# A flag for each block in place of one wait for all record scatters, ahead of the first expert's loads

### What does this kernel compute?

```python
def _L0_ffn_ref(x, router_w, router_b, expert_up, expert_down):
    x_flat = x.reshape(-1, D)                      # 4096 rows of 128
    logits = x_flat @ router_w + router_b
    probs = jax.nn.softmax(logits, axis=-1)
    top_w, top_idx = jax.lax.top_k(probs, TOP_K)   # 2 of 8
    comb = jnp.sum(top_w[..., None] * jax.nn.one_hot(top_idx, E, dtype=x.dtype), axis=1)
    output = jnp.zeros_like(x_flat)
    for e in range(E):
        h = jax.nn.gelu(x_flat @ expert_up[e].T, approximate=False)
        out_e = h @ expert_down[e].T
        output = output + comb[:, e:e + 1] * out_e
    return output.reshape(B, S, D)
x = x + jnp.tanh(g_xattn[0]) * _L0_xattn_ref(_layernorm(x), ctx_1024, ctx_1024, ...)
x = x + jnp.tanh(g_ffn[0]) * _L0_ffn_ref(_layernorm(x), ...)
```

### Which lines change?

The wait of the first expert's loads for the odd chunks' scatters falls to the count that leaves out the last chunk. VectorE compares the end of each possible block (384, 768, ...) with the first expert's next place before the last chunk is placed, and stores 1 where the end is greater (`block_late`). SyncE reads this flag ahead of each load of the first expert and adds it to the wait. The second expert's loads wait for all scatters. The padding of the first expert alone stands ahead of the first load; the second's stands behind the first expert's loads. The three scatters of `pad_rec` to `halves` stand ahead of the last chunk's record scatters on GpSimd. One small DMA of `pad_rec` to the last record raises `pads_in[0]` early, and four small tiles move into an unused part of `w_raw`.

```diff
--- before.py
+++ after.py
@@ -60,9 +60,11 @@
 CHUNK_STEPS = 8
 BODY_STEPS = 82
 SENT0 = 16
+ODD_SENT_FIRST = 16 * 2 * CH * (NC // 2 - 1)
+PAD_PRIMED = 16
 ADDED0 = 16
 SMALL = 16 * 8
-CONSTS = 11
+CONSTS = 12
 FIRST, LAST = 2, NB + 2
 PADDED_AHEAD = 2
 QSCALE = float(HD) ** -0.5
@@ -188,10 +190,13 @@
         places = sb("places", [P, 2, 2, CH], I32)
         pad_rec = sb("pad_rec", [P, PARTS, REC])
         count = sb("count", [1, NE])
-        end_at = sb("end_at", [1, NE], I32)
-        turns_i = sb("turns_i", [1, NE], I32)
-        turns = sb("turns", [1, NE], I32)
-        parts_i = sb("parts_i", [1, NE], I32)
+        block_ends = sb("block_ends", [1, MOST_TURNS])
+        late_row = w_raw[:].rearrange("p a b -> p (a b)")[0:1, PARTS * REC:4 * P]
+        end_at = late_row[:, 0:0 + NE].bitcast(I32)
+        turns_i = late_row[:, NE:NE + NE].bitcast(I32)
+        turns = late_row[:, NE + NE:NE + NE + NE].bitcast(I32)
+        parts_i = late_row[:, NE + NE + NE:NE + NE + NE + NE].bitcast(I32)
+        block_late = late_row[:, NE + NE + NE + NE:NE + NE + NE + NE + MOST_TURNS].bitcast(I32)
         blk = w_raw[:].rearrange("p a b -> p (a b)")[:, 0:PARTS * REC].rearrange("p (a c) -> p a c", a=PARTS)
         blkT = sb("blkT", [P, 2, TRIO], F32R)
         meta_next = sb("meta_next", [P, PARTS, NE + 2])
@@ -269,14 +274,15 @@
             sp.dma_start(down_raw[:, :, :], down.rearrange("e d f -> d e f")).then_inc(exp_in, 16)
 
             sp.wait_ge(const_ok, CONSTS)
+            sp.dma_start(rec[NE * ROOM - 1:NE * ROOM, :], pad_rec[0:1, 0, :]).then_inc(pads_in[0], PAD_PRIMED)
             sp.wait_ge(turns_ok, 1)
 
             def pad_expert(e):
                 at = sp.value_load(end_at[0:1, e:e + 1], min_val=e * ROOM, max_val=e * ROOM + ROWS)
                 sp.dma_start(rec[bass.ds(at, TRIO), :].rearrange("(h p) c -> p h c", p=P), pad_rec[:]).then_inc(pads_in[e], 16)
 
-            for e in range(PADDED_AHEAD):
-                pad_expert(e)
+            sp.wait_ge(pads_in[0], PAD_PRIMED)
+            pad_expert(0)
 
             def load_block(at):
                 sp.dma_start(blk[:], rec[bass.ds(at, TRIO), :].rearrange("(h p) c -> p h c", p=P)).then_inc(blk_in, 16)
@@ -286,12 +292,21 @@
                 n = sp.value_load(turns[0:1, e:e + 1], min_val=1, max_val=MOST_TURNS)
                 if e == 0:
                     sp.wait_ge(sent[0], SENT0 + 16 * NB)
+                elif e == 1:
                     sp.wait_ge(sent[1], 16 * NB)
-                sp.wait_ge(pads_in[e], 16)
+                    sp.wait_ge(pads_in[0], PAD_PRIMED + 16)
+                if e > 0:
+                    sp.wait_ge(pads_in[e], 16)
                 before_last = done
                 with sp.Fori(0, n) as i:
                     sp.wait_ge(meta_ok, done + i + 1)
+                    if e == 0:
+                        late = sp.value_load(block_late[0:1, bass.ds(i, 1)], min_val=0, max_val=1)
+                        sp.wait_ge(sent[1], late * (16 * 2 * CH) + ODD_SENT_FIRST)
+                        sp.wait_ge(pads_in[0], late * 16 + PAD_PRIMED)
                     load_block(i * TRIO + e * ROOM)
+                if e == 0:
+                    pad_expert(1)
                 if e + PADDED_AHEAD < NE:
                     pad_expert(e + PADDED_AHEAD)
                 done = sp.snap(done + n)
@@ -326,6 +341,8 @@
             nc.gpsimd.memset(pad_rec[:], 0.0).then_inc(const_z, 1)
             nc.gpsimd.memset(ones_b[:], 1.0).then_inc(const_ok, 1)
             nc.gpsimd.iota(ids_all[:], pattern=[[2 * P, NB]], base=0, channel_multiplier=2,
+                           allow_small_or_imprecise_dtypes=True).then_inc(const_ok, 1)
+            nc.gpsimd.iota(block_ends[:], pattern=[[TRIO, MOST_TURNS]], base=TRIO, channel_multiplier=0,
                            allow_small_or_imprecise_dtypes=True).then_inc(const_ok, 1)
             nc.gpsimd.iota(ids[:], pattern=[[P, PARTS]], base=2 * ROWS, channel_multiplier=1).then_inc(const_ok, 1)
             nc.gpsimd.iota(room_at[:], pattern=[[ROOM, NE]], base=0, channel_multiplier=0,
@@ -444,15 +461,16 @@
             serve(NB - 1, (NB - 1) % 2, (NB - 1) % V_SLOTS)
             for b in (NB - 2, NB - 1):
                 add_bias(b)
-            for c in (NC - 3, NC - 2, NC - 1):
+            for c in (NC - 3, NC - 2):
                 send(c, c % 2, 0, 2 * CH)
-
-            done = 0
-            pool.wait_ge(turns_ok, 1)
             for part in range(PARTS):
                 nc.gpsimd.indirect_dma_start(
                     halves[:, :], bass.IndirectOffsetOnAxis(ids[:, part:part + 1].bitcast(U32), 0),
                     pad_rec[:, part, 0:P], None).then_inc(added[part], 16)
+            send(NC - 1, 1, 0, 2 * CH)
+
+            done = 0
+            pool.wait_ge(turns_ok, 1)
             for e in range(NE):
                 n = pool.value_load(turns[0:1, e:e + 1], min_val=1, max_val=MOST_TURNS)
                 with pool.Fori(0, n) as i:
@@ -855,6 +873,7 @@
             residual(NB, 0)
             take_places(NC - 2)
             place_rows(0)
+            chain.step(nc.vector.tensor_scalar(block_late[:], block_ends[:], next_at[0:1, 0:1], None, ALU.is_gt))
             normalise(NB - 1, 1, False)
             read_out(NB + 1, 1)
             residual(NB + 1, 1)
```

### What did one profiled run look like?

The page is one execution under the profiler, slowest core; times in us unless marked ns, Lnnn a source line. Parts: engine busy times, 40 slices in busy tenths (PEclk is TensorE's granted clock), DMA queues, the critical chain, the costliest instruction groups (busy, mean ns, idle before and its releaser), DMA issues.

```text
span 487.3 us, 14089 instructions
## 1 busy us (share of the span) xinstructions
PE 425.7 (87%) x4502; PEld 329.2 (68%) x4502; DVE 328.1 (67%) x1127; ACT 308.5 (63%) x890; POOL 259.5 (53%) x313
## 2 busy tenths in 40 slices
PE   2988799999999999999999996907999999999900
PEld 2554466666666676766667664806999999999900
DVE  3798365878888798887988895822556564454553
ACT  1687888989898898988989894611433433434300
POOL 5456743442467385673856817670565555555520
PEclk9999899999999999999999998655999999999975
DMA  4429300000000000000100001122333334232559
GB/s 125 130 87 275 115 1 3 2 2 3 1 25 23 6 30 13 17 29 0 35 12 17 30 3 54 41 88 64 91 90 109 90 83 120 72 93 73 148 175 287
DMA packets 43137, 32.42 MB, mean 67 GB/s; under 512 B 4464, under 2 KB 38768, under 8 KB 43104
## 3 DMA queue, kind: packets, MB, share of 16 engines
q1 hardware_dynamic: 38528, 22.30, 16.8%
q0 software_dynamic: 4576, 9.71, 5.7%
HBM read 18.50 MB, written 13.50 MB: 66 GB/s over the span
## 4 chain that ended last, share of the span: by engine, by line
PE 78%; DVE 6%; DMA 5%; ACT 3%; issue 3%; POOL 2%; SPq 1%; POOLq 0%; DVEq 0%; ACTq 0%
PE bank L1026 14%; PE bank L1014 13%; PE bank L1153 13%; PE bank L1004 11%; PE bank L1144 11%; PE bank L1000 6%; PE bank L1129 2%; PE bank L1041 2%; DMA halves<-probs,ids 2%; PE bank L1034 2%; POOL records L398 1%; DMA KT<-halves 1%; DVE rows_sb L627 1%; PE bank L1043 1%; PE bank L961 1%
## 5 line engine op out<-in xcount | busy, mean ns | idle before, releaser
L518 ACT ACTIVATE probs<-bank,nmax 128x128 f32<-128x128 f32 x512 | 143.8, 396 | 23.0 <-DVE nmax L665 23.0
L462 POOL DMA_INDIRECT halves<-probs,ids x75 | 72.6, 967 | 68.0 <-DVE probs L924 51.9
L665 DVE TENSOR_REDUCE nmax<-bank 128x4 f32<-128x512 f32 x128 | 83.0, 687 | 37.8 <-PE bank L1004 34.9
L599 ACT ACTIVATE rows_sb<-bank 128x384 f32<-128x384 f32 x100 | 49.1, 491 | 93.0 <-PE bank L1144 90.8
L398 POOL DMA_INDIRECT records<-record,places x64 | 63.8, 996 | 50.5 <-DVE places L789 34.8
L541 ACT COPY probsT<-bank 128x512 f32<-128x512 f32 x128 | 75.8, 618 | 7.5 <-PE bank L1014 5.7
L1153 PE MATMUL bank<-KT,rows_sb 128*128 128x128 f32 x600 | 71.8, 277 | 0.0
L1014 PE MATMUL bank<-ident,probs 128*128 128x128 f32 x512 | 71.0, 283 | 0.0
L1153 PEld LDWEIGHTS bank<-KT,rows_sb 128*128 128x128 f32 x600 | 69.7, 194 | 0.0
L1014 PEld LDWEIGHTS bank<-ident,probs 128*128 128x128 f32 x512 | 55.8, 142 | 17.9 <-issue 17.9
L1004 PE MATMUL bank<-Kx,Qx 32*128 32x512 f32 x384 | 61.8, 425 | 0.0
(11 more groups left out here) (162 smaller groups left out, 640.2 us busy)
## 6 DMA issues: line engine op xcount, KB each, us to landing
w_raw<-records SPq DMA_DIRECT2D x26, 207.0 KB, 2.8
x_all<-in_x SPq DMA_DIRECT2D x8, 256.0 KB, 2.9
rows_sb<-in_ctx SPq DMA_DIRECT2D x8, 256.0 KB, 3.1
down_raw<-in_L_ffn_expert_down SPq DMA_DIRECT2D x1, 2048.0 KB, 16.2
QT<-halves SPq DMA_DIRECT2D x8, 256.0 KB, 6.2
KT<-halves SPq DMA_DIRECT2D x8, 256.0 KB, 4.8
out<-x_all SPq DMA_DIRECT2D x8, 256.0 KB, 4.2
records<-pad_rec SPq DMA_DIRECT2D x8, 207.0 KB, 3.2
```

The lines of the kernel that those rows point to most:

```text
L462: nc.gpsimd.indirect_dma_start(halves[:, :], bass.IndirectOffsetOnAxis(ids[:, part:part + 1].bitcast(U32), 0), y[:, part, :], None).then_i ...
L518: e = nc.scalar.activation(probs[:, p, h], bank[g][:, (h - HG * g) * P:(h - HG * g + 1) * P], ACT.Exp, bias=nmax[:, p, h:h + 1])
L665: nc.vector.tensor_reduce(nmax[:, p, HG * g:HG * g + HG], bank[g][:].rearrange("p (h k) -> p h k", h=HG), AX.X, ALU.max, negate=True).then ...
```

### How fast was the old version?

| | before |
|---|---|
| time, median of 3 runs | 486.12 us (485.94 to 486.23) |
| the profiled execution's own time | 489.06 us |
| its span | 487.3 us |
| mean granted TensorE clock | 0.946 |
| TensorE busy | 425.7 us (87%) |
| VectorE busy | 328.1 us (67%) |
| ScalarE busy | 308.5 us (63%) |
| GpSimd busy | 259.5 us (53%) |

### Did it help?

Change in run time: -1.4%.

The changed kernel takes 479.05 us (median of 6 runs, 477.86 to 483.92) against 486.18 us for the kernel before, run beside it (median of 6, 485.94 to 488.25). The ratio is 0.9855, with a 95% interval of 0.9818 to 0.9892: 7.1 us faster.

What follows compares the result with a forecast made beforehand. The prediction took the kernel to be bound here by a wait, not an engine. 486.1 - 7.3 + 0.2 = 479.0, stated as 479.2 us for some chance of a late second block; range 477.4 to 481.2.

Steps and rivals of the forecast that it cites:

- What bounds the passage: Before the first expert's first block: TensorE idles 14.10 us for its load; transposes start 7.3 us earlier, the expert stage moving as one.
- What ends last afterwards: For the first load: the memset behind VectorE's weight splits, at 319.41; 1.1 us allowed for the flag, 3.2 us of flight.
- Which blocks are free: First expert's three blocks: those ending at 384 and 768 are free, only the third is late, its load not waiting.
- What is given back: On the way to the turns (the stored block counts): one VectorE operation of 0.16 us, 0.2 in the sum.
- The priming scatters: Three scatters now ahead of the last chunk's: its last scatter lands about 1 us later, near 329; third load doesn't wait.
- The clock: TensorE's clock after the idle stretch: no gain, as the first block still runs at 1.2 GHz.
- The side case of a late second block: First expert's second block late too: some chance, 2 us back, so 479.2 was stated after a sum of 479.0.
- The way to slower: First block flagged late too, its load waiting for scatters landing 1.1 us later: 487.7 us; slower given 0.03 overall.

### Why was the prediction right?

The main cause of the measured outcome: the first expert's first block no longer waits for the last chunk's record scatters. Its load is asked for 5.59 us behind the moment at which the block counts are known, and not 12.84, 7.25 us less of waiting where 7.1 us were gained. The control shows it: with all of the change in place but every block flagged late, the kernel took 487.31 us beside 479.23 with the true flags.

- **What bounds the passage.** The forecast said that TensorE is idle there for one load alone and that a shorter wait moves all that follows. TensorE's idle time went from 14.10 to 6.60 us. The third block's transposes to the last took 117.17 us before and 117.14 after, so the expert stage did move as one.
- **What ends last afterwards.** The forecast named the memset behind VectorE's weight splits and 1.1 us from there to the load's request, for SyncE's reading of the flag. The request came 1.09 us behind that memset, 1.10 us in a second trace. What the flag's reading alone takes of this was not measured. The time from the request to the transposes was put at 3.2 us and measured 2.92.
- **Which blocks are free.** It said that only the third is late. The first load was asked for at 319.16 and the second at 324.20, with record scatters still being sent, so both were free. The third was asked for at about 329.8, where 331 had been forecast, 4.9 us behind the last scatter's request, where such scatters took 2.5 to 3.0 us until the load that waited for them, and so without a wait. Its flag has to be set, since three blocks hold all of the expert's rows, but no trace shows the flag itself.
- **What is given back.** The sum had 0.2 us for VectorE's comparison, on the way to the block counts. It took 0.21 us at 300.26, 13 us ahead of them. What it cost the kernel can't be told: the block counts came 1.40 us earlier after the change than before, so other differences between the two executions hide it.
- **The priming scatters.** The forecast had the last record scatter 1 us later, since the three scatters of `pad_rec` to `halves` now stand ahead of it, and no one the worse. Against the moment of the block counts it is asked for 1.44 us later than before, and 2.11 us later than in the same kernel with the priming scatters put back behind it; that kernel took 478.23 us, which cannot be told from the change. A term of the right sign, undersized, and off the path.
- **The clock.** The forecast took no gain from it, and the first block did start at 1.2 GHz in both. The traced execution of before kept that level until after 339 us, 8 us from its restart, and the changed kernel for 5.6 us, which put 1.3 us between these two traces. It isn't put down to the shorter idle time: the kernel with every flag late, with 14.65 us of idle, went from the first to the third transposes in 11.41 us, near the changed kernel's 11.06 and not the 12.37 of before.
- **The side case of a late second block** was priced at 2 us. With the second block flagged late the kernel took 483.27 us, 4.0 more than with the true flags, with an interval of 1.4 to 6.8 that leaves the 2 possible. In its trace TensorE's stall was 2.01 us as priced, and 2.83 us more went to matmuls at 1.2 GHz, since the clock rose only at 336.0. The price had no term for this. The case did not occur with the true flags, so the forecast time was not hurt by it.
- **The way to slower** was a first block flagged late, priced at 487.7 us; the forecast's own terms, 486.1 and 1.1 and 0.2, add up to 487.4. With every block flagged late the kernel took 487.31 us.

The sum of 479.0 and the stated 479.2 stand against 479.05. Part of this nearness is luck: the changed kernel's runs spread over 6 us.

The Trainium skill, in "TensorE: Matmul & The Clock Gate", Part 1 on the clock gate, says that one and the same kernel has different numbers of matmuls at the low clock from run to run. The page says it of a kernel's start; the traces here show the restart behind the idle time. Two executions of the changed kernel hardly differ there, with 5.6 and 5.7 us from the first transposes to the rise. Over kernels that do the same matmuls the time does vary: 8.3 us before the change, 5.4 us with the priming scatters put back (a mean clock of 0.61 in the microsecond from 327) and 6.3 us with every block flagged late (0.51 in the one from 335).

### What carries over to other kernels?

Where a consumer waits for a producer's full count, ask which of its pieces need the last part: a flag for each piece, worked out ahead of the last part, took 7.25 us off the wait here, with 1.1 us left between the last event waited for and the request, the flag's reading in it. Read the new limit before you count the gain: only the distance to the next event that ends last is won, here VectorE's weight splits. And where a short stall falls into a stretch at the lower clock, allow for more than its length: 2.01 us of stall came with 4.0 us of time here, though the cause of the rest isn't shown.

### What did the hardware show beyond expectation?

With the first expert's second block made to wait for the last chunk's scatters, TensorE stalled for 2.01 us at 1.2 GHz, 6.5 us after its restart. The clock rose 14.4 us after the restart in place of 5.6, and the down product's 24 matmuls took 5.31 us in place of 2.84. One trace has it, and in it the clock was already later than the 5.6 us when the stall began. The medians, 4.0 us up for 2.0 us of stall, point the same way, but their interval of 1.4 to 6.8 us holds 2.0 too. Without any stall the kernel before took 8.3 us to the rise.

From the request of the last record scatter to the request of the load that waited for it, it took 2.97 us before the change, 2.54 us in the changed kernel with every block of the first expert made to wait for it, and 2.90 us with the second block made to wait. The Trainium skill, in "DMA: Bandwidth & Descriptors" under the anatomy of one DMA from GpSimd, says that such a transfer has a fixed cost of about 2.0 us, most of it the confirmation that the last byte has landed. These traces show the total alone. Without the 0.96 us that GpSimd is busy with the request, 1.58 to 2.01 us are left, near the page's figure and mostly below it.
